# Causal mask of the row-maximum scores moved into spare contraction rows, transfers of the maxima moved to ScalarE's queue

## The edit

The stacks are now 128 rows deep. For the row-maximum scores, their lower 32 rows carry powers of two: row r is nonzero in the query stack for the four queries 4r to 4r+3 of each block of 128, and in the key stack for those four keys and all later ones of the block. The products add a large negative number (2^27 and more in size) where the key lies behind the query, 2^-5 in size on the diagonal, and next to nothing below it; the row maximum only shifts the exponent, so softmax is not changed by it. The diagonal block of the scores is computed in a matmul of its own over all 128 rows; the columns to its left in another, over 96. The mask matmul and its tile are gone. Rows 96 and 97 of both stacks are now overwritten by the maxima and by ones once the scores are there, and every load puts the mask's two rows back. The transfers of the maxima, and one of the ones, are issued by ScalarE.

```diff
@@ -48,14 +48,14 @@
 SIDE_AT = (0, 1, 4, 6, 8, 10, 12, 14, 16, 18)
 STORE_AT = (4, 12, 20)
 OPENING = NT - len(SIDE_AT)
-CONSTANTS = 14
+CONSTANTS = 8
 LOADS, LOAD = 10, 1512
 LATE = NE * NW - LOADS * LOAD
 RANK = 16
 GROUP = 32
 LORA_ROWS = 3 * GROUP
 EPS = 1e-5
-MASKED = -1.0e30
+MASK_ROWS, MASK_STEP, MASK_OWN, MASK_FAR = 32, 32, -5, 75
 
 
 def setup_tables():
@@ -72,6 +72,22 @@
     cos = np.cos(np.concatenate([ang, ang], 1)).astype(np.float32)
     sin = np.sin(np.concatenate([-ang, ang], 1)).astype(np.float32)
     return np.stack([cos, sin], 1)
+
+
+def mask_rows():
+
+    group = P // MASK_ROWS
+    query = np.zeros((MASK_ROWS, P), np.uint32)
+    key = np.zeros((MASK_ROWS, P), np.uint32)
+    power = lambda e: (e + 127) << 7
+    at = [MASK_STEP * (group - 1 - 2 * i) // 2 for i in range(group)]
+    for r in range(MASK_ROWS):
+        key[r, (r + 1) * group:] = power(MASK_FAR) | 0x8000
+        for i in range(group):
+            query[r, r * group + i] = power(at[i])
+            key[r, r * group + i] = power(MASK_OWN - at[i]) | 0x8000
+    rows = np.concatenate([np.tile(query, (1, TPB)), np.tile(key, (1, TPB)), np.full((2, T), power(0), np.uint32)])
+    return (rows[:, 0::2] | rows[:, 1::2] << 16).astype(np.uint32).view(np.float32)
 
 
 def split_product(nc, out, wh, wl, xh, xl, first=True, last=True):
@@ -150,8 +166,8 @@
         sb = lambda n, shape, dt=F32: ctx.enter_context(nc.sbuf_tensor(n, shape, dt))
         m.wo_l = nc.alloc_sbuf_tensor_at("wo_l", [P, KD, D], F32R, offset=nc.sbuf_base)
         m.wo_l_at = nc.sbuf_base
-        qs = [sb(f"q_stack{i}", [KM, G, T], BF16) for i in range(BUF)]
-        ks = [sb(f"k_stack{i}", [KM, T], BF16) for i in range(BUF)]
+        qs = [sb(f"q_stack{i}", [P, G, T], BF16) for i in range(BUF)]
+        ks = [sb(f"k_stack{i}", [P, T], BF16) for i in range(BUF)]
         row_max = [sb(f"row_max{i}", [P, G * TPB]) for i in range(2)]
         max_hl = [sb(f"max_hl{i}", [P, 2 * G * TPB], BF16) for i in range(2)]
         maxT = [sb(f"maxT{i}", [2 * G * TPB, P], BF16) for i in range(2)]
@@ -203,11 +219,11 @@
                     sp.dma_start(qs[b][row:row + count * DH, :, :], dram.q_parts[g * G:(g + 1) * G, 0:count, :, tok].rearrange("h a d t -> (a d) h t")).then_inc(s.qs_in[b], 16)
                     row += count * DH
                 sp.dma_start(ks[b][0:KS, :], dram.k_stack[:, g * DH:(g + 1) * DH, tok]).then_inc(s.qs_in[b], 16)
-
-            def maxima(n):
-                sp.wait_ge(s.maxT_ready, n + 1)
-                for part in range(2):
-                    sp.dma_start(qs[n % BUF][KS + part:KS + part + 1, :, :], maxT[n % 2][part * G * TPB:(part + 1) * G * TPB, :]).then_inc(s.max_in[n % BUF], 16)
+                load_mask(b, 0, KM - KS)
+
+            def load_mask(b, lo, hi):
+                sp.dma_start(qs[b][KS + lo:KS + hi, :, :], dram.mask_query[lo:hi, :].unsqueeze(1).to_broadcast([hi - lo, G, T])).then_inc(s.qs_in[b], 16)
+                sp.dma_start(ks[b][KS + lo:KS + hi, :], dram.mask_key[lo:hi, :]).then_inc(s.qs_in[b], 16)
 
             sp.dma_start(m.x[:, 0:TPB, :], dram.x[0:T, :].rearrange("(t p) d -> p t d", p=P)).then_inc(s.x_first_in, 16)
             sp.dma_start(w_raw[:, :, 0:D], dram.wqT.rearrange("(k p) n -> p k n", p=P)).then_inc(s.wq_in, 16)
@@ -215,18 +231,17 @@
                 sp.dma_start(w_raw[:, :, lo:hi], src.rearrange("(k p) n -> p k n", p=P)).then_inc(s.qkv_w_in, 16)
             sp.dma_start(rope[:], dram.rope.rearrange("(t p) a d -> p t a d", p=P)).then_inc(s.rope_in, 16)
             sp.dma_start(m.x[:, TPB:NT, :], dram.x[T:NB * T, :].rearrange("(t p) d -> p t d", p=P)).then_inc(s.x_in, 16)
+            for b in range(BUF):
+                load_mask(b, KM - KS, MASK_ROWS)
             store_parts(0)
             for n in range(3):
                 load(n)
-            maxima(0)
             sp.dma_start(m.wo_raw[:], dram.woT.rearrange("(k p) n -> p k n", p=P)).then_inc(s.wo_in, 16)
             sp.wait_ge(s.const, CONSTANTS)
             sp.dma_start(m.router_raw[:, :, 0:NE], dram.routerT.rearrange("(k p) n -> p k n", p=P)).then_inc(s.router_in, 16)
             for n in range(ATT):
                 if n + 3 < ATT:
                     load(n + 3)
-                if n + 1 < ATT:
-                    maxima(n + 1)
                 if n in STORE_AT:
                     store_parts(STORE_AT.index(n) + 1)
                 if n >= ATT - LOADS:
@@ -250,21 +265,14 @@
 
             nc.gpsimd.memset(m.ident[:], 0.0).then_inc(s.const, 1)
             nc.gpsimd.memset(m.ident16[:], 0.0).then_inc(s.const, 1)
-            nc.gpsimd.memset(m.causal[:], 0.0).then_inc(s.const, 1)
             nc.gpsimd.memset(m.eps[:], EPS).then_inc(s.const, 1)
-            pool.wait_ge(s.const, 4)
+            pool.wait_ge(s.const, 3)
             for tile in (m.ident, m.ident16):
                 nc.gpsimd.affine_select(out=tile[:], in_=tile[:], compare_op=ALU.not_equal, fill=1.0, base=0,
                                         pattern=[[-1, P]], channel_multiplier=1).then_inc(s.const, 1)
-            nc.gpsimd.affine_select(out=m.causal[:], in_=m.causal[:], compare_op=ALU.is_ge, fill=MASKED, base=0,
-                                    pattern=[[-1, P]], channel_multiplier=1).then_inc(s.const, 1)
             nc.gpsimd.memset(m.v_pad[:], 0.0).then_inc(s.const, 1)
-            pool.wait_ge(s.const, 8)
+            pool.wait_ge(s.const, 6)
             nc.gpsimd.memset(m.v_pad[:, :, :, DH:DH + 1], 1.0).then_inc(s.const, 1)
-            for b in range(BUF):
-                pool.wait_ge(s.const, 9 + b)
-                nc.gpsimd.memset(ks[b][KS:KM, :], 1.0).then_inc(s.const, 1)
-            pool.wait_ge(s.const, 9 + BUF)
             nc.gpsimd.memset(m.router_raw[:], 0.0).then_inc(s.const, 1)
             rotated(0)
             for t in range(1, OPENING):
@@ -323,14 +331,20 @@
                 a.wait_ge(s.weighted, n * TPB + TPB)
                 nc.scalar.copy(ctxT[n % 2][:], ps_o).then_inc(s.ctxT_ready, 1)
 
+            def max_out(n):
+                a.wait_ge(s.maxT_ready, n + 1)
+                for part in range(2):
+                    nc.scalar.dma_start(qs[n % BUF][KS + part:KS + part + 1, :, :], maxT[n % 2][part * G * TPB:(part + 1) * G * TPB, :]).then_inc(s.max_in[n % BUF], 16)
+                nc.scalar.dma_start(ks[n % BUF][KS:KM, :], dram.ones_rows).then_inc(s.max_in[n % BUF], 16)
+
             def max_copy(n):
                 a.wait_ge(s.maxT_turned, n + 1)
                 if n >= 2:
-                    a.wait_ge(s.max_in[(n - 2) % BUF], 32 * ((n - 2) // BUF + 1))
+                    a.wait_ge(s.max_in[(n - 2) % BUF], 48 * ((n - 2) // BUF + 1))
                 nc.scalar.copy(maxT[n % 2][:], bank("max", n).bitcast(BF16)[0:2 * G * TPB, 0:P]).then_inc(s.maxT_ready, 1)
 
             nc.scalar.preload_act_table(ACT.Sqrt)
-            a.wait_ge(s.const, 4)
+            a.wait_ge(s.const, 3)
             deviation(0, TPB)
             a.wait_ge(s.wq_in, 16)
             nc.scalar.copy(wh[:, :, 0:D], w_raw[:, :, 0:D]).then_inc(s.qkv_wh, 1)
@@ -338,7 +352,7 @@
             a.wait_ge(s.qkv_w_in, 32)
             nc.scalar.copy(wh[:, :, D:QKV], w_raw[:, :, D:QKV]).then_inc(s.qkv_wh, 1)
             xn_high(1)
-            a.wait_ge(s.const, 9)
+            a.wait_ge(s.const, 7)
             for t in range(OPENING):
                 v_copy(t)
                 if t:
@@ -353,6 +367,7 @@
             part_mid(OPENING - 1)
             nc.scalar.preload_act_table(ACT.Exp)
             max_copy(0)
+            max_out(0)
             for n in range(ATT):
                 exps(n, 0)
                 exps(n, 1)
@@ -370,6 +385,8 @@
                     xn_high(first_half(n))
                 if second_half(n) is not None:
                     v_copy(second_half(n))
+                if n + 1 < ATT:
+                    max_out(n + 1)
                 for r in (6, 7, 8):
                     exps(n, r)
                 if second_half(n) is not None:
@@ -588,15 +605,16 @@
                 i, hs = A_GROUPS[k]
                 w = (i + 1) * P
                 if k == 0:
-                    pe.wait_ge(s.qs_in[n % BUF], 64 * (n // BUF + 1))
+                    pe.wait_ge(s.qs_in[n % BUF], 96 * (n // BUF + 1) + 32)
                 if n * RA + k >= 3:
                     pe.wait_ge(s.row_max, n * RA + k - 2)
                 else:
                     read(*opened[k])
                 out = score_bank(n, k)
                 for o, h in enumerate(hs):
-                    nc.tensor.matmul(out[:, o * w:(o + 1) * w], qs[n % BUF][0:KS, h, i * P:(i + 1) * P], ks[n % BUF][0:KS, 0:w], start=True, stop=False)
-                    last = nc.tensor.matmul(out[:, o * w + i * P:(o + 1) * w], m.ident16[:], m.causal[:], start=False, stop=True)
+                    if i:
+                        nc.tensor.matmul(out[:, o * w:o * w + i * P], qs[n % BUF][0:KS, h, i * P:(i + 1) * P], ks[n % BUF][0:KS, 0:i * P], start=True, stop=True)
```

(9 more changed lines are left out.)

## The program it belongs to

```python
q = (x @ Wq.T).reshape(b, t, H, DH).transpose(0, 2, 1, 3)
k = (x @ Wk.T).reshape(b, t, HKV, DH).transpose(0, 2, 1, 3)
v = (x @ Wv.T).reshape(b, t, HKV, DH).transpose(0, 2, 1, 3)
q, k = rope(q), rope(k)
qg = q.reshape(b, HKV, G, t, DH)
scores = einsum('bhgtd,bhkd->bhgtk', qg, k) / sqrt(DH)
scores = where(causal, scores, finfo(float32).min)
attn = softmax(scores, axis=-1)
ctx = einsum('bhgtk,bhkd->bhgtd', attn, v)
```

## The kernel as it stood

| | |
|---|---|
| time, median of 3 runs | 1393.39 us (1393.06 to 1394.26) |
| profiled execution: time, span | 1392.89 us, 1391.2 us |
| busy over the span: TensorE, VectorE, ScalarE, GpSimd | 89%, 60%, 46%, 22% |
| 230 to 350 us, per 30 us: TensorE busy | 28.48, 29.13, 29.51, 29.28 us |
| the same: VectorE busy | 22.67, 22.32, 23.31, 22.41 us |
| the same: ScalarE busy | 17.00, 18.97, 16.95, 18.37 us |
| granted clock in these four stretches | 1.00 |

### One profiled run, no edit

How to read it: one execution, slowest core, us unless ns; L and a number is a source line. 1 busy time by engine, 2 the same in 40 slices (tenths; PEclk the granted TensorE clock), 3 DMA queues, 4 the chain that set the end, 5 groups by cost and what they waited for, 6 DMA issues and landing times. The chain is left out here.

```text
span 1391.2 us, 19987 instructions
## 1 busy us (share of the span) xinstructions
PE 1243.8 (89%) x7018; PEld 889.7 (64%) x7019; DVE 829.4 (60%) x1636; ACT 636.7 (46%) x1174; POOL 306.1 (22%) x328
## 2 busy tenths in 40 slices
PE   5489999999899897479998899988999999999997
PEld 4345555555453576356665587876887787787886
DVE  5577677777684675512222446477676846846644
ACT  2235556566566443223333235365454653645433
POOL 3213233233222222212221012023012411301100
PEclk9889999999999898599999999999999999999999
DMA  4231311312443044664443555236434423222231
GB/s 168 77 95 44 112 31 52 104 44 68 134 136 103 24 182 182 228 217 145 149 151 124 196 170 189 73 97 200 168 127 139 142 69 107 83 98 77 86 141 38
DMA packets 89554, 165.90 MB, mean 119 GB/s; under 512 B 10672, under 2 KB 51152, under 8 KB 87152
## 3 DMA queue, kind: packets, MB, share of 16 engines
q1 hardware_dynamic: 83136, 143.90, 30.8%
q0 software_dynamic: 6320, 20.71, 5.2%
HBM read 117.13 MB, written 47.19 MB: 118 GB/s over the span
## 5 line engine op out<-in xcount | busy, mean ns | idle before, releaser
L443 DVE TENSOR_REDUCE row_max<-ps_banks 128x1 f32<-128x512 f32 (+3 forms) x352 | 214.3, 637 | 73.5 <-PE ps_banks L599 71.4
L319 ACT ACTIVATE weightsT<-ps_banks 128x512 f32<-128x512 f32 (+1 forms) x352 | 183.0, 563 | 123.1 <-PE ps_banks L617 121.5
L598 PE MATMUL ps_banks<-k_stack,q_stack 96*128 96x256 bf16 (+3 forms) x512 | 140.2, 308 | 19.1 <-DMA k_stack<-k_stack 17.7
L617 PE MATMUL ps_banks<-q_stack,k_stack 98*128 98x256 bf16 (+3 forms) x512 | 129.9, 306 | 12.5 <-DMA q_stack<-maxT 7.8
L248 POOL TENSOR_SCALAR_AFFINE_SELECT weightsT<-weightsT 128x512 f32<-128x512 f32 x128 | 79.9, 636 | 235.6 <-ACT weightsT L319 235.6
L79 PE MATMUL ps_gate<-xc,gate_up_h 128*128 128x512 f32 x240 | 97.2, 405 | 13.5 <-DVE gate_up_l L1565 7.8
L1525 ACT CAST act_h<-act 128x512 fp32r<-128x512 f32 x60 | 37.1, 619 | 150.5 <-DVE act L1681 150.5
L1205 PE MATMUL slot_ps_g<-experts,slot_xT 128*128 x376 | 97.1, 403 | 7.6 <-issue 1.7
L599 PE MATMUL ps_banks<-causal,ident 128*128 128x128 bf16 x512 | 101.1, 223 | 0.0
L1681 DVE TENSOR_TENSOR act<-silu,ps_up 128x512 f32<-128x512 f32 x60 | 40.9, 681 | 98.1 <-issue 65.9
L79 PE MATMUL ps_up<-xc,gate_up_h 128*128 128x512 f32 x240 | 97.1, 405 | 1.7 <-DVE act L1681 1.7
(11 more groups left out here) (247 smaller groups left out, 2633.2 us busy)
## 6 DMA issues: line engine op xcount, KB each, us to landing
slot_y<-slot_y SPq DMA_DIRECT2D x47, 256.0 KB, 2.9
raw_g<-folded_g SPq DMA_DIRECT2D x17, 512.0 KB, 3.2
xc<-xnT SPq DMA_DIRECT2D x8, 1024.0 KB, 8.1
wo_raw<-folded_g SPq DMA_DIRECT2D x16, 512.0 KB, 3.4
experts<-in_experts SPq DMA_DIRECT2D x10, 756.0 KB, 4.5
q_parts<-qkT_parts SPq DMA_DIRECT2D x48, 128.0 KB
q_stack<-q_parts SPq DMA_DIRECT2D x32, 192.0 KB
experts<-in_experts SPq DMA_DIRECT2D x2, 2364.0 KB, 10.8
```

Source lines behind the costliest of these rows:

```text
L319: nc.scalar.activation(weights(n, j)[:, hs[0]:hs[-1] + 1, 0:w], scoreT_bank(n, r)[:, 0:len(hs) * w].rearrange("p (h n) -> p h n", n=w), AC ...
L443: nc.vector.tensor_reduce(row_max[n % 2][:, at:at + (len(hs) - 1) * TPB + 1:TPB], score_bank(n, k)[:, 0:len(hs) * w].rearrange("p (h n) -> ...
L598: nc.tensor.matmul(out[:, o * w:(o + 1) * w], qs[n % BUF][0:KS, h, i * P:(i + 1) * P], ks[n % BUF][0:KS, 0:w], start=True, stop=False)
L617: last = nc.tensor.matmul(scoreT_bank(n, r)[:, o * w:(o + 1) * w], ks[n % BUF][0:KM, j * P:(j + 1) * P], qs[n % BUF][0:KM, h, j * P:T], st ...
```

## Timing with the edit

Run time went up by 0.7%.

| | before | after |
|---|---|---|
| time, median | 1393.22 us (4 runs) | 1402.58 us (4 runs, 1401.12 to 1404.34) |
| ratio after to before | | 1.007, 95% interval 1.0051 to 1.0089 |
| span of the profiled execution | 1391.2 us | 1399.3 us |
| TensorE busy over the span | 1243.8 us | 1228.8 us |

A forecast was written before the change was run, and what follows sets the result against it. TensorE was taken to set the pace in the attention stage. From 1393.4 us, 13 us net came off (30 - 13 - 4), 5 us for SyncE's queue, and 1 us was added for the opening: 1376 us, range 1358 to 1398.

The forecast's parts named there:

- the price of ScalarE's issues: Three transfers issued per group ahead of exponentials 6 to 8: some 0.5 us of TensorE stall, 13 us in the sum.
- what waits on the exponential banks take of the mask product's time: Attention stage: some of the shorter TensorE time turns into waits on the two exponential banks, 4 us in the sum.
- The bound: Attention stage, 230 to 350 us: TensorE sets the pace, busy 28.5 to 29.5 us in every 30; VectorE and ScalarE have room.
- Removing the mask product: Behind each of 512 score products, about 0.058 us of TensorE issue goes: 30 us, 0.93 us per head group.
- the wider contraction: Score products over 128 rows for 96: said to add nothing to the columns.
- ScalarE's idle 1.27 us: ScalarE's idle time before 366.74 us in the timeline, said to take up the rest of the 1.7 us of issuing.
- The maxima leaving SyncE's queue: Maxima no longer stand behind waiting loads and stores: of 7.8 us of TensorE waiting, 5 us counted as won back.
- The opening: Two more transfers in each load were said to cost about 1 us once, at the opening.
- the way to the other side: Issues above 0.58 us each or late landing: 1.1 us stall per group, none of 5 us back, about 1400 us; slower 0.19.

## Looking back

### Why the prediction was wrong

The forecast was 1376 us, faster; the measured time is 1402.6 us, 0.7% slower. The main cause is that ScalarE issues three transfers in every one of the 32 head groups but the last, ahead of exponentials on which TensorE soon waits: put back on SyncE, with the mask rows kept, the kernel took 1389.8 us, a ratio of 0.9947 (0.9926 to 0.9967) to the kernel before, against 1.007 with the change whole. That the issuing does it, and not what the transfers carry or when they land, was shown in two ways. With three transfers of no use added on ScalarE to that kernel, for which nothing waits, the ratio rose from 0.9947 to 1.0104. And with the change's own transfers issued 2.1 us earlier, which in the groups with a key and value product is while ScalarE is without work, those groups lost nothing (11.62 us, as with SyncE issuing), and the ratio was 1.0012.

The step that failed is the price of ScalarE's issues, 13 us in the prediction and 30 us in the traces. A second term was too small as well: what waits on the exponential banks take of the mask product's time, 4 us in the prediction and 14.5 us in the traces.

Point by point. A group's length is the distance from one transposition of the maxima to the next. Groups are plain, or hold the key and value product of a later sequence, or hold the products of one of its normalised tiles. "At the stores" means the three groups in which SyncE's stores for the next sequence fall, and counts what they take over their kind.

- *The bound.* The prediction had TensorE setting the pace, busy 28.5 to 29.5 us in every 30, and ScalarE with room. On shares that is so, but at several places of a group the limit is the round from the transposed scores through one exponential and back, over two PSUM banks. This is what lay behind both of the terms that missed.
- *Removing the mask product, counted as 30 us (512 products of 0.058 us, 0.93 us in a group), less 4 us for waits on those banks.* With no mask at all the groups were shorter by 0.46, 0.40 and 0.89 us, for plain groups, with key and value product and with normalised tile; with the mask rows, and SyncE issuing, nearly the same, 0.42, 0.39 and 0.84 us. From first to last group, the stores aside, the kernel with the mask rows and SyncE issuing gained 15.5 us (352.6 us for 356.3, with 22.2 us for 10.4 us at the stores), and the one without any mask 14.4 us. In groups with a normalised tile nearly all of the 0.93 us came out; in the others about half went into waits for ScalarE. In one stretch of 1.27 us of a plain group six mask products (0.35 us) were gone, and 1.17 us remained, as TensorE then waited for the first of four exponentials. That the wider contraction adds nothing was right: the groups with the mask rows were within 0.05 us of those without any mask.
- *ScalarE's issues, counted as 0.4 to 0.5 us in a group and 13 us in all.* This is the step that turned the sign. The duration of the issues was right: 1.17 us for two and 0.45 us for the third, 1.65 us in one piece. The stall of TensorE was not: said to be 0.5 us, it was 0.75 us in a plain group (transposed scores 3.19 us behind the transposition of the maxima for 2.44), and 0.11 us more came at the weighted product, which waits for GpSimd's mask of the late exponentials. Nor did ScalarE's idle 1.27 us take up the rest: 0.8 us of the 1.65 us was taken up. And the prediction charged less to groups with projection work. The issues cost 0.86 us in plain groups (9.78 for 8.92), 0.70 us with a normalised tile (12.33 for 11.63), and the most, 1.16 us, with the key and value product (12.78 for 11.62), where ScalarE first waits 2.16 us for VectorE, copies the values and only then issues, right in front of the exponentials. From first to last group the change took 363.0 us against 352.6 us with SyncE issuing; with 2.5 us for 22.2 us at the stores, everywhere else it lost 30.1 us, 0.97 us in a group.
- *The maxima leaving SyncE's queue, counted as 5 us back.* Right in kind, and larger: 7.9 us against before (10.4 to 2.5 us at the stores). It was 5 us of waits in the prediction; in the 350 to 380 us stretch the granted clock was also 0.89 before, where 6.8 us ran at the lower level (1.2 GHz), from within TensorE's wait of 5.4 us on, and 1.00 after.
- *The opening, counted as 1 us longer.* The first transposition of maxima came 1.3 us earlier. Then, in the 80 to 110 us stretch, the granted clock was 0.83 where it had been 1.00, and the first two groups took 2.3 us more between them.

With measured terms, from first to last group: -15.5 for the mask, +30.1 for the issues, -7.9 at the stores, 6.7 us (363.0 - 356.3). The three are differences between the same three traces, so they must add up to it; what the experiments add is which cause each belongs to. Against the prediction's 26, 13 and 5 us they are 10.5 us too little gained, 17 us more lost, and 3 us more gained.

The prediction named the way to the other side: longer issues or a late landing, 1.1 us of stall in a group, nothing of the 5 us back, about 1400 us (its own numbers give 1404 us, and its range ended at 1398). The time came near that, and the loss of 0.97 us too, but not by that way: each issue took no longer than said, the landing held nothing up in the group followed through, and the 5 us came back all the same.

The Trainium skill (DMA: Bandwidth & Descriptors, "Issuing engines are not separate DMA queues") says that starting transfers from several engines saves only the time that the sequencer needs to initiate them, usually small beside the transfer. Here it is not small beside it: before, an issue of the maxima held SyncE for 0.58 us, and 1.7 us passed from issue to landing. The trace also shows the other side of that saving: what SyncE was spared stood as 1.65 us in ScalarE's own order, and came out in the time at up to one for one (0.49 us later exponentials, 0.50 us longer groups, between two runs).

What stays open: part of the spread between the spans and the medians of the experiments lies behind the attention stage, where they do not differ (927.4 to 937.4 us from the end of attention to the end of the program, 933.3 us before and 933.6 us after). The end of attention itself was 2.5 us longer after the change, which no experiment took apart. Of the 30.1 us some may belong to the granted clock at the start (0.83 in the 80 to 110 us stretch after the change, 0.89 with SyncE issuing), and that part is not separated. And with the old mask kept and two issues on ScalarE, four groups were 1.0 to 2.6 us longer because or partly because the issues took 2.01 to 2.36 us there for 1.17 us; what held them up is not known.

### What to carry to other kernels

An engine that is busy half the time may still be the one that a pipeline of two banks waits for several times in each round; work put into its order is free only where its next instruction would have waited anyway, so look up what it does in the 2 us around the place, not its share. A matmul taken out of the stream is worth its issue time only up to the next wait of the round: here 0.4 to 0.9 us of 0.93, the most where other work of TensorE filled that wait. And where one queue carries urgent small transfers behind loads that wait for stores, price that wait by itself: it was 10.4 us before, 16.2 us once the groups were shorter, and 22.2 us with further transfers in the same queue as well.

### What was not expected of the hardware

Issuing one transfer held ScalarE's instruction order for 0.45 to 0.62 us in the steady groups (1.17 us for two of the maxima, 0.45 us for the ones, 1.25 us for two between places in memory), as long as on SyncE (1.16 us for two of the maxima), and in a few groups two took 2.01 to 2.36 us; meanwhile the profile books ScalarE as idle and names an unrelated TensorE instruction as what ended the idle time. A contraction over 128 rows in place of 96, with the stationary rows loaded twice for a split product, cost nothing that could be measured: starts of 128-column products stayed 0.06 us apart, and the groups were within 0.05 us of those with no mask. The same removal of 16 products of 0.06 us was worth 0.46 us in one kind of group and 0.89 us in another.
